# Scaling the router's part of the scores on ScalarE instead of VectorE, in an attention and mixture-of-experts kernel

**Trace summary.** One profiled execution on the slowest core, in us unless ns is written; L12 is line 12 of the kernel. 1 busy time (PEld: TensorE's weight loads), 2 busy tenths in 40 slices (PEclk: granted clock), 3 DMA queues, 4 the chain that ended last, 5 costly groups with the idle time before them and its releaser, 6 DMA issues.

```text
span 514.5 us, 16619 instructions
## 1 busy us (share of the span) xinstructions
PE 493.3 (96%) x4040; PEld 436.4 (85%) x4040; DVE 473.6 (92%) x1985; ACT 344.6 (67%) x927; POOL 287.0 (56%) x398
## 2 busy tenths in 40 slices
PE   7999999999999899899999999999999999999993
PEld 6788888888887688688888899998989999999992
DVE  5899999999999998879998999998989999999995
ACT  4778778887887688677777778877444444444441
POOL 4227777777776567865543444454445454454454
PEclk9999999999999999999999999999999999999998
DMA  8999999999999998999999999978999999999941
GB/s 308 324 358 338 397 403 400 390 400 387 400 402 392 382 320 270 326 367 412 411 413 412 409 409 370 374 269 289 416 413 417 416 416 416 416 415 416 380 176 72
DMA packets 65610, 189.12 MB, mean 368 GB/s; under 512 B 9582, under 2 KB 9710, under 8 KB 65520
## 3 DMA queue, kind: packets, MB, share of 16 engines
q1 hardware_dynamic: 44352, 120.20, 62.3%
q0 software_dynamic: 20800, 67.65, 32.9%
q10 hardware_dynamic: 368, 0.22, 0.1%
HBM read 114.04 MB, written 78.73 MB: 375 GB/s over the span
## 4 chain that ended last, share of the span: by engine, by line
PE 61%; DVE 13%; issue 9%; DMA 8%; ACT 4%; SPq 3%; POOLq 0%; POOL 0%; DVEq 0%; ACTq 0%
PE rd L520 9%; PE bank L520 9%; PE bank L498 8%; PE bank L366 7%; DMA x_sb<-in_x 5%; PE rd L536 5%; PE rd L537 4%; PE rd L411 4%; PE bank L345 3%; PE rd L412 3%; PE bank L379 3%; DMA z_shared<-z_rows 3%; PE rd L527 2%; DVE z_shared L1115 2%; ACT xn L606 2%
## 5 line engine op out<-in xcount | busy, mean ns | idle before, releaser
L675 ACT COPY hT<-bank 128x512 f32<-128x512 f32 x140 | 81.9, 585 | 52.1 <-PE bank L498 51.3
L366 PE MATMUL bank<-cc_sb,xnT 128*128 128x136 f32 x512 | 80.8, 286 | 0.0
L520 PE MATMUL bank<-wg_sb,hT 128*128 x560 | 80.3, 287 | 0.4 <-ACT hT L675 0.4
L520 PE MATMUL rd<-wg_sb,hT 128*128 x560 | 80.2, 286 | 0.0
L1220 POOL DMA_INDIRECT x_rows<-xe x64 | 65.6, 1025 | 24.8 <-issue 19.6
L520 PEld LDWEIGHTS bank<-wg_sb,hT 128*128 128x128 f32 x560 | 72.6, 190 | 0.6 <-issue 0.6
L520 PEld LDWEIGHTS rd<-wg_sb,hT 128*128 128x128 f32 x560 | 72.7, 190 | 0.1
L366 PEld LDWEIGHTS bank<-cc_sb,xnT 128*128 128x128 f32 x512 | 68.6, 191 | 2.1
L536 PE MATMUL rd<-dn_a,ggT_a 128*128 x140 | 67.0, 479 | 2.7 <-DVE ggT_b L1105 1.9
L1235 POOL DMA_INDIRECT out_x<-z_shared x41 | 39.9, 974 | 43.7 <-DVE z_shared L1115 39.6
L1115 DVE SCALAR_TENSOR_TENSOR z_shared<-rd,z_shared 128x512 f32<-128x512 f32 x77 | 57.7, 749 | 1.9 <-PE rd L537 0.2
(11 more groups left out here) (169 smaller groups left out, 1186.6 us busy)
## 6 DMA issues: line engine op xcount, KB each, us to landing
cc_sb<-in_cc SPq DMA_DIRECT2D x64, 532.0 KB, 7.2
z_shared<-z_rows SPq DMA_DIRECT2D x41, 516.0 KB, 19.6
x_sb<-in_x SPq DMA_DIRECT2D x64, 256.0 KB, 6.4
z_own<-z_rows SPq DMA_DIRECT2D x29, 516.0 KB, 19.6
z_shared<-x_rows SPq DMA_DIRECT2D x36, 260.0 KB, 12.6
z_own<-x_rows SPq DMA_DIRECT2D x34, 260.0 KB, 11.8
z_rows<-pad SPq DMA_DIRECT2D x8, 516.0 KB, 8.4
wg_sb<-in_wg SPq DMA_DIRECT2D x8, 288.0 KB
```

What stands on the lines that cost most here:

```text
L366: mm = pe.matmul(sc_ps[:, 0:S + E], xnT[:, n % 2, k, :], by_feature(n, k, S + E), start=False, stop=(k == KD - 1))
L520: mm = pe.matmul(gu_ps[q % 2][:, 0:GU], hT[:, q % 2, k, :], wg_flat[:, bass.ds(at + k * GU, GU)], start=(k == 0), stop=(k == KD - 1))
L675: act.copy(hT[:, q % 2, :, :], hT_ps[q % 2][:].rearrange("p (k s) -> p k s", k=KD)).then_inc(hT_ready, 1)
```

**Starting point.**

| what | value |
|---|---|
| median of 3 runs | 516.38 us (516.1 to 516.94) |
| profiled execution | 516.38 us, span 514.5 us |
| TensorE (PE) busy, matmul | 493.3 us, 96% |
| VectorE (DVE) busy | 473.6 us, 92% |
| ScalarE (ACT) busy | 344.6 us, 67% |
| GpSimd (POOL) busy | 287.0 us, 56% |
| DMA | 189.12 MB, mean 368 GB/s |
| mean granted TensorE clock | 0.995 |

**Reference program.**

```python
x = x + xattn(layernorm(x), ctx_2048, mask)       # softmax(scores / sqrt(512)) @ ctx
h = layernorm(x)
scores = softmax(h @ G)                           # 8 experts
value, indices = top_k(scores, 2)
x = x + sum over the chosen experts of w * ((silu(h @ gate) * (h @ up)) @ down + (h @ lora_A) @ lora_B)
```

**Modification.**

`keep_part`, which reads the 8 router columns of the scores' bank, multiplies them by `std1` and writes `xg`, leaves VectorE's program, where it stood right behind `mask_scores`. It becomes an activation with a scale on ScalarE, right before `softmax_exp` of the same tile. There it first waits for `masked_ready`, as `softmax_exp` does; TensorE's wait for `part_ready` now waits for ScalarE.

```diff
         @block.scalar
+            def keep_part(n):
+                m, b = divmod(n, TB)
+                act.wait_ge(masked_ready, n + 1)
+                if n >= 2:
+                    act.wait_ge(logit_ready, n - 1)
+                act.activation(xg[:, n % 2, :], sc_ps[:, S:S + E], ACT.Copy, scale=std1[:, m % 2, b:b + 1]).then_inc(part_ready, 1)
...
                 if in_sweep(t, 1):
+                    keep_part(t - 1)
                     softmax_exp(t - 1)
...
         @block.vector
-            def keep_part(n):
-                m, b = divmod(n, TB)
-                if n >= 2:
-                    dve.wait_ge(logit_ready, n - 1)
-                dve.tensor_scalar(xg[:, n % 2, :], sc_ps[:, S:S + E], std1[:, m % 2, b:b + 1], None, ALU.mult).then_inc(part_ready, 1)
...
                 if in_sweep(t, 1):
                     mask_scores(t - 1)
-                    keep_part(t - 1)
```

**Forecast.** The prediction took VectorE to bound the sweep, with TensorE and the DMA engines close behind. A gain of 5 us less a tail loss of 1.7 gave about -3.3 us: 513.1 us, range 508.3 to 518.0 us.

**Outcome.** Slower: a run takes 0.58% more time than it did.

The changed kernel takes 519.83 us (519.33 to 520.52, 5 runs) against 516.94 us before (516.1 to 517.94, 5 runs): a ratio of 1.0058, 95% interval 1.0037 to 1.0081. It is 2.9 us slower. The forecast was 513.1 us, with a range from 508.3 to 518.0 us. The profiled execution of the changed kernel has a span of 517.7 us, 3.2 us more than before.

A forecast was written before the change was run, and what follows sets the result against it.

The forecast's parts named there:

- VectorE sets the pace: Sweep up to about 165 us: VectorE is the limit for some 50 tiles; at most 11 us won, 5 us taken.
- The DMA engines cap the gain at 6 us: Sweep: faster tiles would ask for about 423 GB/s; from 395 to 412 there is 4%, about 6 us.
- ScalarE has room: Sweep: ScalarE goes from 40.1 to about 43.4 us; tiles with a dn copy come close, taking part of the 6 us.
- In the last tiles the chain of waits gets longer: Most of the last 10 tiles: the new ScalarE operation lengthens the chain by about 0.2 us, losing 1.5 to 2 us.
- The rival named in the forecast: All 64 tiles: later exponential, TensorE waits in about half; +3.4 us, 519.8 us; chance of slower by over 0.2%: 0.22.

**Why the prediction was wrong.**

**Main cause.** Between tiles 8 and 44 the sweep's pace is held by two limits that lie very close together: VectorE's own work, and a ring in which TensorE and ScalarE wait for each other (scores, exponential, transposed probabilities, `pT`, readout, copy of xnT, next scores). The change relieved the first and lengthened the second. With one unused operation of 0.30 us added on ScalarE and nothing else changed, the kernel before took 520.42 us instead of 517.45, as much more as the changed kernel (519.83 instead of 516.94). With the operation taken out on VectorE and put nowhere (the router's logits then lack the part that comes from x), tiles 8 to 44 took 111.73 us instead of 112.12.

**VectorE sets the pace, so its 0.22 us per tile are worth up to 11 us, and 5 us of them will arrive.** This is the step that failed. VectorE's 99% busy share was real, and its direction costs: one operation of 0.25 us more on it made 527.14 us of 516.7. But the busy share said nothing of how close the next limit was. With the operation put nowhere the time was 514.8 us instead of 516.7. The sweep in the two traces differs by 2.4 us: 1.2 in the first eight tiles, of which 0.5 is a wait for a load of x that only the trace of the kernel before has, 0.4 in tiles 8 to 44, and 0.8 in the last 20, where VectorE also computes the table of blocks. So the whole saving is about 2 us, and hardly any of it lies where the forecast put it. The term was also too large from the start: VectorE's next operation begins 0.14 us after this one and overlaps its record of 0.22 us, so the forecast's 50 tiles hold about 7 us (an estimate, 50 x 0.14) and not 11.

**The DMA engines cap the gain at 6 us.** The changed kernel moved 385 GB/s between 100 and 150 us instead of 395, because the tiles came slower. Without the operation on either engine tiles 12 to 44 moved 400 GB/s instead of 398, and VectorE waited there for two loads of x, 0.8 us together, where the kernel before has no such wait. So late loads may take a small part of a gain already at this pace; whether they cap it at 6 us no run was fast enough to show.

**ScalarE has room, with 40.1 of 50 us busy, for one more operation of 0.2 us.** As an average the share was right, and as an argument it failed. The operation took 273 ns. Where ScalarE also copies `dn`, the experts' down weights (0.71 us), it goes from one operation to the next without idle time. With an unused operation of 0.30 us only in the 32 tiles of the steps without such a copy the kernel took 517.46 us, with it only in the 32 tiles of the other steps 519.03, against 516.04 before. In tiles 20 to 44 that is 75.22 and 76.45 against 75.14 us. The forecast saw these tiles and took only a part of 1 us off the gain for them; the unused operation in them alone cost 3.0 us.

**In the last tiles the chain of waits gets longer: a loss of 1.5 to 2 us.** The loss did not appear: from tile 44 on the changed kernel took 61.94 us against 62.02. ScalarE's load without VectorE's saving costs something there: 1.1 us with the unused operation on ScalarE alone (63.12 us), 2.1 us in the changed kernel with VectorE's time filled again (64.14 us), though that refill was somewhat too long. VectorE's saving gives as much back. The forecast had booked the saving in the stage before.

**The rival named in the forecast: everything on ScalarE comes later and TensorE waits in half the tiles, 519.8 us.** This is what happened, with one difference: in the changed kernel TensorE's additional wait stands at the next tile's scores (6.1 us in 16 of 32 tiles instead of 1.1 in 7), behind the release of the scores' bank, and not at the transposed probabilities. Where the wait shows does not decide the time. With the operation ahead of the copy of xnT this wait fell to 0.6 us, the wait at the transposed probabilities rose instead, and the time was 520.53 us. With the operation behind the exponential, where the release is 0.6 us later, the time was 527.02 us, so a release that comes late enough costs by itself. That the rival's 519.8 us meets the measured 519.83 is luck: its terms were 6.4 us lost and 3 won, where the operation on ScalarE alone cost 3.0 and its absence on VectorE brought about 2.

**The sum.** An operation on ScalarE alone costs 3.0 us by the medians (3.7 by the ratio of 1.0071), and VectorE's saving takes about 2 us off. This leaves 1 to 1.7 us of the measured 2.9. The rest may be the release of the bank by ScalarE: the changed kernel with VectorE refilled stands at a ratio of 1.0111, 2 us above the unused operation alone. But the intervals of the two overlap, and the excess of the refill could make these 2 us by itself. How the loss divides between the later exponential and the later release stays open; the runs do show that an operation more on ScalarE costs about as much as the change did, and that VectorE's saving finds hardly any use between tiles 8 and 44.

Also open is whether two buffers for the scores would free the release from the ring. It was not tried, as all eight banks are in use. The Trainium skill, "PSUM — Partial Sum Buffer", section "PSUM bank collisions raise a hardware error", says that two engines may not access one bank in the same partitions at once, even for reads, so the unused columns of the bank would not do; no run here shows it.

**What to carry to other kernels.**

A busy share of 99% meant here that more work on the engine cost, and not that less work paid: before work is moved off it, look for the next limit, and a direct way is a run in which the operation is left out and put nowhere. Read what an operation costs its engine from its start to the start of the next one, since records can overlap. An engine with 20% of idle time on average, as ScalarE here, can be without room in those steps of a software pipeline where its extra jobs fall; if work must go there, try it in the light steps first. A wait that the profile names is where a ring's lost time shows, so price a fix by the period of the ring and not by that wait.

**What the runs showed that was not expected.**

VectorE and the ring of TensorE and ScalarE were balanced so closely that 0.4 us in 112 us was all that relieving VectorE brought. In such a state work added on either side costs at once (an operation of 0.25 us on VectorE: 5.5 us in 36 tiles; one of 0.303 us on ScalarE: 3.7 us in 36 tiles, 0.7 of them a wait for a load of x). VectorE's operations of few columns overlap in the records: the one of 221 ns lets the next start after 140 ns, the added one of 253 ns after 170 ns, and the cost of the latter (5.5 us in 36 tiles, 0.15 us each) follows the second figure. The same 8-column operation on the scores' bank took 221 ns on VectorE and 273 ns on ScalarE, though ScalarE's copy of 16 columns from another bank took 172 ns: here a copy of few columns was not a safe guide for an activation with a scale from a tile.
